# Attention scores from two fp32r parts on row halves in place of three bf16 parts on 72 rows

**Profiler page.** How to read it: one execution, slowest core, us unless ns; L and a number is a source line. 1 busy time by engine, 2 the same in 40 slices (tenths; PEclk the granted TensorE clock), 3 DMA queues, 4 the chain that set the end, 5 groups by cost and what they waited for, 6 DMA issues and landing times.

```text
span 978.9 us, 18148 instructions
## 1 busy us (share of the span) xinstructions
PE 953.3 (97%) x5212; PEld 361.5 (37%) x5212; DVE 794.0 (81%) x1493; ACT 660.0 (67%) x1363; POOL 159.9 (16%) x496
## 2 busy tenths in 40 slices
PE   6999989999999999999999999999999999998998
PEld 4666643333333333333333333333333333232565
DVE  5788799888888888888888888888888888871565
ACT  3565534777777777777777777777777777778442
POOL 7243320111111111111111111111111112111130
PEclk8999987999999999999999999999999999999999
DMA  3213220000000000000000000000000000000011
GB/s 95 68 47 109 68 66 20 19 20 20 20 20 20 20 19 19 19 20 24 22 23 22 19 19 19 19 19 19 19 19 19 19 19 20 1 2 1 22 32 33
DMA packets 28661, 26.78 MB, mean 27 GB/s; under 512 B 4048, under 2 KB 21712, under 8 KB 28624
## 3 DMA queue, kind: packets, MB, share of 16 engines
q1 hardware_dynamic: 27936, 25.73, 8.5%
q10 hardware_dynamic: 688, 0.59, 0.2%
HBM read 19.10 MB, written 6.82 MB: 26 GB/s over the span
## 4 chain that ended last, share of the span: by engine, by line
PE 90%; ACT 4%; DVE 4%; issue 1%; POOL 1%; DMA 0%; ACTq 0%; DVEq 0%
PE bank L943 26%; PE bank L931 24%; PE bank L899 22%; PE bank L850 4%; PE bank L839 3%; PE bank L840 3%; PE bank L963 2%; DVE mx L738 2%; ACT x_hat L497 1%; ACT probs L595 1%; PE bank L828 1%; PE bank L875 1%; PE bank L864 1%; PE bank L952 1%; PE bank L867 1%
## 5 line engine op out<-in xcount | busy, mean ns | idle before, releaser
L738 DVE TENSOR_REDUCE mx<-bank 128x1 f32<-128x512 f32 x1024 | 635.3, 683 | 96.8 <-PE bank L899 92.9
L595 ACT ACTIVATE probs<-bank 128x512 f32<-128x512 f32 x1024 | 535.0, 602 | 178.7 <-PE bank L931 178.5
L899 PE MATMUL bank<-k_op,q_op 96*128 96x512 bf16 x1024 | 393.7, 387 | 3.5 <-DVE mx L738 3.5
L931 PE MATMUL bank<-q_op,k_op 99*128 99x512 bf16 x1024 | 387.4, 382 | 3.4 <-ACT probs L595 3.4
L943 PE MATMUL bank<-probs,v 128*32 128x512 f32 x2048 | 272.7, 605 | 0.1
L931 PEld LDWEIGHTS bank<-q_op,k_op 99*128 99x128 bf16 x1024 | 99.2, 98 | 266.4 <-ACT probs L595 162.2
L899 PEld LDWEIGHTS bank<-k_op,q_op 96*128 96x128 bf16 x1024 | 100.3, 98 | 117.5 <-DVE mx L738 55.5
L651 DVE SCALAR_TENSOR_TENSOR gated<-th,bank 128x512 f32<-128x512 f32 x48 | 34.9, 728 | 51.4 <-ACT th L523 51.1
L943 PEld LDWEIGHTS bank<-probs,v 128*32 128x32 f32 x2048 | 40.3, 108 | 91.5 <-ACT probs L595 89.0
L523 ACT ACTIVATE th<-bank 128x512 f32<-128x512 f32 x48 | 28.6, 595 | 47.3 <-PE bank L840 47.1
L430 POOL TENSOR_TENSOR r_mix<-r_sum,omw 128x16 f32<-128x16 f32 x32 | 7.1, 223 | 300.3 <-DVE r_sum L768 300.3
(11 more groups left out here) (90 smaller groups left out, 485.1 us busy)
## 6 DMA issues: line engine op xcount, KB each, us to landing
q_op<-q_spill SPq DMA_DIRECT2D x64, 144.0 KB
k_op<-k_spill SPq DMA_DIRECT2D x96, 48.0 KB
q_spill<-q_p SPq DMA_DIRECT2D x8, 384.0 KB, 2.9
x_n<-x SPq DMA_DIRECT2D x8, 256.0 KB, 2.9
x_r<-x SPq DMA_DIRECT2D x8, 256.0 KB, 3.3
out<-out_c SPq DMA_DIRECT2D x8, 256.0 KB, 2.3
k_spill<-k_p SPq DMA_DIRECT2D x8, 192.0 KB, 3.2
q_op<-m_rows SPq DMA_DIRECT2D x32, 12.0 KB
```

What stands on the lines that cost most here:

```text
L595: act.activation(probs[:, i % 2, q, :], t_b[(4 * i + q) % 3][:, :], ACT.Exp, scale=SM_SCALE).then_inc(p_ready, 1)
L738: dve.tensor_reduce(mx[:, par, q // 2, st, q % 2:q % 2 + 1], a_b[n % 3][:, :], AX.X, ALU.max).then_inc(a_used, 1)
L899: mm(a_b[idx % 3][:, :], q_op[0:MAXROW, slot, g, P * st:P * st + P], k_op[0:MAXROW, slot, 512 * half:512 * half + 512], start=True, stop=T ...
L931: mm(t_b[idx % 3][:, :], k_op[0:MAXROW + PARTS, u, P * i:P * i + P], q_op[0:MAXROW + PARTS, u, g, 512 * half:512 * half + 512], start=True ...
```

**Starting point.**

| | us |
|---|---|
| time, median of 3 runs (lowest to highest) | 982.08 (981.74 to 982.34) |
| span of the profiled execution (the page gives no other time of it) | 978.9 |
| TensorE busy | 953.3 (97%) |
| TensorE weight loads (overlap its products) | 361.5 (37%) |
| VectorE busy | 794.0 (81%) |
| ScalarE busy | 660.0 (67%) |
| GpSimd busy | 159.9 (16%) |

**Reference program.**

```python
x = x + 0.5 * ffn(layernorm(x), w_gate, w_up, w_down)   # hidden 384, silu(gate) * up, int weights / 127
x = x + attn(layernorm(x), Wq, Wk, Wv, memory, memory_norm, memory_weight)
x = x + 0.5 * ffn(layernorm(x), w_gate, w_up, w_down)

def attn(x, ...):                       # 16 query heads of 8, 8 key/value heads, two query heads per key head
    q, k, v = x @ Wq, x @ Wk, x @ Wv
    scores = einsum('bsnd,btnd->bnst', q4, k4) / sqrt(8)      # 1024 x 1024 for each head
    a_dot = einsum('bnst,btnd->bsnd', softmax(scores), v4)
    a_mem = (elu(q) @ memory) / (elu(q) @ memory_norm)
    w = sigmoid(memory_weight)
    return a_dot * (1 - w) + a_mem * w
```

**Modification.** q and k are each split into two parts, the first rounded to fp32r and the second the rest in fp32r; four products of parts over 32 rows replace nine over 72. One row more holds the ones and zeros for the maximum product (33 rows), and three more the negated maxima (36 rows). The first query head of a pair lies on partitions 0 to 63, the second on 64 to 127, with the keys loaded to both halves. `quarter` and `other_quarter` set which head a product belongs to, so that a score product and the maximum product behind it are of different heads, and thus halves. The third parts and their operations on ScalarE and VectorE go; the spilled parts and the loaded operands are 4 bytes an element; the maxima are brought in by two transfers for each pair.

```diff
-PARTS = 3
+PARTS = 2
+MPARTS = 3
 QROWS = PARTS * PARTS * DH
-MAXROW = 96
-ZROW = QROWS // 32 * 32
+MAXROW = QROWS + 1
+HALF = P // GROUP
...
-        q_op = sb("q_op", [P, SLOTS, GROUP, S], bf16)
-        k_op = sb("k_op", [P, SLOTS, S], bf16)
+        q_op = sb("q_op", [P, SLOTS, S], f32r)
+        k_op = sb("k_op", [P, SLOTS, S], f32r)
...
+        def quarter(q):
+            return q % GROUP, q // GROUP
+        def other_quarter(q):
+            return GROUP - 1 - q % GROUP, q // GROUP
...
                 for g in range(GROUP):
                     v = q_spill[bass.ds(J * (GROUP * DH) + g * DH, DH), :, :]
-                    sp.dma_start(q_op[0:QROWS, slot, g, :],
+                    sp.dma_start(q_op[HALF * g:HALF * g + QROWS, slot, :].bitcast(f32),
...
-                for a in range(PARTS):
-                    v = k_spill[bass.ds(J * DH, DH), a, :]
-                    sp.dma_start(k_op[R * a:R * a + R, slot, :],
+                    for a in range(PARTS):
+                        v = k_spill[bass.ds(J * DH, DH), a, :]
+                        sp.dma_start(k_op[HALF * g + R * a:HALF * g + R * a + R, slot, :].bitcast(f32),
...
-                act.activation(q_p[:, h, 0, :], q_b[:, :], ACT.Copy).then_inc(q1_done, 1)
+                act.activation(q_p[:, h, 0, :].bitcast(f32r), q_b[:, :], ACT.Copy).then_inc(q1_done, 1)
...
-                act.wait_ge(q_res, at(2, pair, h + 1))
-                act.activation(q_p[:, h, 1, :], q_r[:, :], ACT.Copy).then_inc(q2_done, 1)
-                act.wait_ge(k_res, at(2, pair, h + 1))
-                act.activation(k_p[:, h, 1, :], k_r[:, :], ACT.Copy).then_inc(k2_done, 1)
...
-                dve.tensor_tensor(q_r[:, :], q_b[:, :], q_p[:, h, 0, :], ALU.subtract).then_inc(q_res, 1)
+                dve.tensor_tensor(q_p[:, h, 1, :].bitcast(f32r), q_b[:, :], q_p[:, h, 0, :], ALU.subtract
+                                  ).then_inc(q2_done, 1)
...
-                dve.wait_ge(q2_done, at(2, pair, h + 1))
-                dve.tensor_tensor(q_p[:, h, 2, :], q_r[:, :], q_p[:, h, 1, :], ALU.subtract).then_inc(q3_done, 1)
-                dve.wait_ge(k2_done, at(2, pair, h + 1))
-                dve.tensor_tensor(k_p[:, h, 2, :], k_r[:, :], k_p[:, h, 1, :], ALU.subtract).then_inc(k3_done, 1)
...
-                dve.tensor_reduce(mx[:, par, q // 2, st, q % 2:q % 2 + 1], a_b[n % 3][:, :], AX.X, ALU.max
+                g, half = other_quarter(q)
+                dve.tensor_reduce(mx[:, par, g, st, half:half + 1], a_b[n % 3][:, :], AX.X, ALU.max
...
-                g, half = q // 2, q % 2
-                mm(a_b[idx % 3][:, :], q_op[0:MAXROW, slot, g, P * st:P * st + P],
-                   k_op[0:MAXROW, slot, 512 * half:512 * half + 512], start=True, stop=True).then_inc(a_ready, 1)
+                g, half = other_quarter(q)
+                rows = slice(HALF * g, HALF * g + MAXROW)
+                mm(a_b[idx % 3][:, :], q_op[rows, slot, P * st:P * st + P],
+                   k_op[rows, slot, 512 * half:512 * half + 512], start=True, stop=True).then_inc(a_ready, 1)
...
-                g, half = q // 2, q % 2
-                mm(t_b[idx % 3][:, :], k_op[0:MAXROW + PARTS, u, P * i:P * i + P],
-                   q_op[0:MAXROW + PARTS, u, g, 512 * half:512 * half + 512], start=True, stop=True
+                g, half = quarter(q)
+                rows = slice(HALF * g, HALF * g + MAXROW + MPARTS)
+                mm(t_b[idx % 3][:, :], k_op[rows, u, P * i:P * i + P],
+                   q_op[rows, u, 512 * half:512 * half + 512], start=True, stop=True
                    ).then_inc(t_ready, 1)
```

More of the change, by code:

```diff
@@ L45 @@
 VPAD = 32
-MCOLS = GROUP * PARTS * TILES
+MCOLS = GROUP * MPARTS * TILES
 def build(nc, x, wq, wk, wv, memory, memory_norm, memory_weight, wg_t, wu_t, wd_t, out):
-    f32, bf16, i32 = mybir.dt.float32, mybir.dt.bfloat16, mybir.dt.int32
+    f32, bf16, i32, f32r = mybir.dt.float32, mybir.dt.bfloat16, mybir.dt.int32, mybir.dt.float32r
     ALU, ACT, AX = mybir.AluOpType, mybir.ActivationFunctionType, mybir.AxisListType
-    q_spill = nc.dram_tensor("q_spill", [PAIRS * GROUP * DH, PARTS, S], bf16, kind="Internal").ap()
-    k_spill = nc.dram_tensor("k_spill", [PAIRS * DH, PARTS, S], bf16, kind="Internal").ap()
+    q_spill = nc.dram_tensor("q_spill", [PAIRS * GROUP * DH, PARTS, S], f32, kind="Internal").ap()
+    k_spill = nc.dram_tensor("k_spill", [PAIRS * DH, PARTS, S], f32, kind="Internal").ap()
     x_rows = x.rearrange("b (t p) d -> p (b t) d", p=P)
@@ L100, in build @@
         xn_t = sb("xn_t", [P, CH])
-        q_p = sb("q_p", [P, 2, PARTS, CH], bf16)
-        k_p = sb("k_p", [KV, 2, PARTS, CH], bf16)
-        q_r, k_r = sb("q_r", [P, CH]), sb("k_r", [KV, CH])
+        q_p = sb("q_p", [P, 2, PARTS, CH])
+        k_p = sb("k_p", [KV, 2, PARTS, CH])
         q_neg, q_exp, q_elu = sb("q_neg", [P, CH]), sb("q_exp", [P, CH]), sb("q_elu", [P, CH])
@@ L114, in build @@
         m_neg, m_res = sb("m_neg", [P, GROUP, TILES]), sb("m_res", [P, GROUP, TILES])
-        m_parts = sb("m_parts", [P, 2, PARTS, GROUP, TILES], bf16)
-        m_rows = sb("m_rows", [MCOLS, 2, P], bf16)
+        m_parts = sb("m_parts", [P, 2, GROUP, MPARTS, TILES], bf16)
+        m_rows = sb("m_rows", [MCOLS, 2, P])
         probs = sb("probs", [P, 2, 2 * GROUP, 512])
@@ L149, in build @@
         q_ps, k_ps, v_ps, v_sb = sem("q_ps"), sem("k_ps"), sem("v_ps"), sem("v_sb")
-        q1_done, q_res, q2_done, q3_done = sem("q1_done"), sem("q_res"), sem("q2_done"), sem("q3_done")
-        k1_done, k_res, k2_done, k3_done = sem("k1_done"), sem("k_res"), sem("k2_done"), sem("k3_done")
+        q1_done, q2_done, k1_done, k2_done = sem("q1_done"), sem("q2_done"), sem("k1_done"), sem("k2_done")
         q_min, q_expd, q_elud, am_ps = sem("q_min"), sem("q_expd"), sem("q_elud"), sem("am_ps")
@@ L164, in build @@
         AHEAD_CHUNK = {0: (0, 0), 1: (0, 1), 3: (1, 0)}
-        LOADS = GROUP + PARTS
+        LOADS = GROUP + GROUP * PARTS
         block = ctx.enter_context(nc.Block())
@@ L251, in load_pair @@
                     v = q_spill[bass.ds(J * (GROUP * DH) + g * DH, DH), :, :]
-                    sp.dma_start(q_op[0:QROWS, slot, g, :],
+                    sp.dma_start(q_op[HALF * g:HALF * g + QROWS, slot, :].bitcast(f32),
                                  bass.AP(v.tensor, v.offset, [[0, PARTS], [S, R], [1, S]])).then_inc(loaded[slot], 16)
-                for a in range(PARTS):
-                    v = k_spill[bass.ds(J * DH, DH), a, :]
-                    sp.dma_start(k_op[R * a:R * a + R, slot, :],
-                                 bass.AP(v.tensor, v.offset, [[PARTS * S, DH], [0, PARTS], [1, S]])
-                                 ).then_inc(loaded[slot], 16)
+                    for a in range(PARTS):
+                        v = k_spill[bass.ds(J * DH, DH), a, :]
+                        sp.dma_start(k_op[HALF * g + R * a:HALF * g + R * a + R, slot, :].bitcast(f32),
+                                     bass.AP(v.tensor, v.offset, [[PARTS * S, DH], [0, PARTS], [1, S]])
+                                     ).then_inc(loaded[slot], 16)
             def spill(pair, h):
-                sp.wait_ge(q3_done, at(2, pair, h + 1))
+                sp.wait_ge(q2_done, at(2, pair, h + 1))
                 sp.dma_start(q_spill[bass.ds(pair * P, P), :, h * CH:(h + 1) * CH],
                              q_p[:, h, :, :]).then_inc(spilled[h], 16)
-                sp.wait_ge(k3_done, at(2, pair, h + 1))
+                sp.wait_ge(k2_done, at(2, pair, h + 1))
                 sp.dma_start(k_spill[bass.ds(pair * KV, KV), :, h * CH:(h + 1) * CH],
@@ L293, in _ @@
                 if c == CHUNKS - 2:
-                    sp.wait_ge(op_set, 3)
+                    sp.wait_ge(op_set, 2)
                     for h in range(2):
@@ L306, in m_to_operand @@
                 sp.wait_ge(m_sb, at(1, K, 1))
-                sp.dma_start(q_op[MAXROW:MAXROW + PARTS, slot, :, :].rearrange("a g (t p) -> a (g t) p", p=P),
-                             m_rows[:, par, :]).then_inc(m_in, 16)
+                for g in range(GROUP):
+                    sp.dma_start(q_op[HALF * g + MAXROW:HALF * g + MAXROW + MPARTS, slot, :].bitcast(f32)
+                                 .rearrange("a (t p) -> a t p", p=P),
+                                 m_rows[MPARTS * TILES * g:MPARTS * TILES * (g + 1), par, :]).then_inc(m_in, 16)
             m_to_operand(0, 0, 0)
@@ L340, in constant_rows @@
             def constant_rows():
-                pool.memset(q_op[:, :, :, :], 0.0).then_inc(op_set, 1)
+                pool.memset(q_op[:, :, :].bitcast(f32), 0.0).then_inc(op_set, 1)
+                pool.memset(k_op[:, :, :].bitcast(f32), 1.0).then_inc(op_set, 1)
                 pool.wait_ge(op_set, 2)
-                pool.memset(k_op[MAXROW:P, :, :], 1.0).then_inc(op_set, 1)
-                pool.wait_ge(op_set, 3)
             for h in range(2):
@@ L409, in split_max @@
                 wait_alone(pool, m_split, at(5, K, 1))
```

(43 more changed lines are left out.)

**Effect.** Run time went up by 2.5%.

The kernel became slower: 1,004.34 us median (1,000.78 to 1,013.42) against 981.97 us (four executions; the 982.08 us ahead was the median of three), a ratio of 1.0246 (95% interval 1.0199 to 1.0293). Its spread is wider than before's 981.74 to 982.34, and its four executions differ in their mean granted TensorE clock, 0.907 to 0.925.

A forecast was written before the change was run, and what follows sets the result against it. The prediction took TensorE to bound steady attention before the change and VectorE, at 2.48 us a round, after it. Savings of 85 us in attention and 2 us in projection gave 982 - 87 = 895 us, range 872 to 965.

The forecast's parts named there:

- The two halves run side by side, a pair at 0.22 to 0.32 us: TensorE in attention: score and maximum product overlap on different row halves, giving a round of 2.0 to 2.4 us.
- products of 0.54 us even in pairs: Strongest way to slower: fp32r products take 0.54 us even paired, round 3.26 us, near 1,085 us; chance of slower 0.11.
- weight loads one after the other: TensorE in attention: exposed loads of both halves come in turn; pairs 0.4 us, round 2.7 us, about 945 us; no own chance.
- VectorE's 2.48 us become the limit: Attention round: VectorE's four maxima of 0.62 us bound it in place of TensorE, saving 85 us of at most 96.
- three banks keep it fed during the weighted values: Attention round: three score banks should keep VectorE supplied while TensorE does the weighted values; no separate size.
- The clock stays full: TensorE in attention: an unstated assumption of the sum that the granted clock does not fall; no size or chance given.
- Fewer residual operations save 2 us: Projection stage: fewer residual operations may give another 2 us.
- larger loads stay hidden: Operand loads: the larger transfers cost no time, at a DMA share of 0.06 in steady attention.

**Why the prediction was wrong.**

The prediction forecast 895 us; 1,004.34 us were measured. The main cause of the slowdown is TensorE's clock. The products on 33 and 36 rows left it at 1.2 GHz for about 130 us of attention, where a round (eight products and one set of weighted values) took 4.20 us and not 2.74; with the rows filled up with zeros to 61 and 64, and no other edit, the kernel took 960.29 us, 44 us less than the changed kernel and 20 us less than the one before.

- *The two halves run side by side, a pair at 0.22 to 0.32 us.* Mechanism and size hold: the two products of a pair start together, the second pair follows at 0.34 us and the third at 0.23, 0.29 us on the mean, where two products took 0.44 us before. The fourth pair waits, and that belongs to the next step. With score and maximum product on the same half again, a round took 2.94 us and not 2.74. The prediction's ways to slower, products of 0.54 us even in pairs or weight loads one after the other, did not happen. (Its 0.54 us is busy time divided by count, 51.7/96; those records overlap, and their mean is 0.62 us.)
- *VectorE's 2.48 us become the limit; three banks keep it fed during the weighted values.* This step failed. Between two sets of weighted values TensorE issues four score and four maximum products, and each kind has three banks. The fourth score product waits until the first exponential has emptied its bank, and the fourth maximum product waits for the first maximum; the weighted values, 1.0 us, stand behind both. The round is 0.44 us for the first product, 0.61 for its exponential, 0.62 for the last pair and 1.00 for the values, 2.73 us with the issue between, and no engine is full. That a product waits for the work of three products before was known of the kernel; the prediction did not walk a round with it. Cutting the first exponential and the first maximum to half their columns together (with filled rows) brought the round to 2.48 us and the time to 899.26 us; cutting the second ones by as much left 2.73 us and 959.91 us. Cutting the first exponential alone (956.59 us) changed almost nothing, since the chain through VectorE is as long. That the shortened round equals four whole maxima of 0.62 us is chance: one of its maxima was halved, and VectorE was busy 347.28 of 400 us. So at the full clock the change was worth about 21 us over attention, not 85. The Trainium skill, "TensorEngine Tiling (Array Packing)", section "PSUM Bottleneck", says that tiling speeds up TensorE and not the emptying of PSUM. The trace agrees: the maximum stayed at 0.62 us and the exponential at 0.52.
- *The clock stays full.* This step failed too, and it turned a gain into a loss. The sum took it over from the steady rows of the kernel before, which show 1.00, and no rival of the prediction named it. Ahead of attention the clock is low in all three kernels (0.50 from 140 to 150 us before, after and with filled rows); what differs is when it rises. Before the change it was 1.00 from 160 us on, with filled rows from 173 us on; in the kernel after it stayed at 0.50 over the first 42 us of attention, while TensorE was busy 42.00 us of them. It fell to about 0.5 again from 823 to 895 us and from 912 us to the end of attention. Just ahead of the fall at 823 us TensorE had been idle for 0.68 us behind VectorE; in the kernel with filled rows idle times as long (0.68 us behind ScalarE at 818 us, 0.67 behind VectorE at 831 us) left the clock full. Waits do not explain the first stretch: with the weighted values issued earlier TensorE was busy 138.96 of 140 us at a clock of 0.50. The Trainium skill, "TensorE: Matmul & The Clock Gate", section "Loop structure matters more than you think", says that the loop nest decides whether matmuls stay warm, and gives dense, back-to-back ones as the good case. These rows differ: the products left no gap in the records of 42.00 us, and the clock stayed at 0.50.
- *Fewer residual operations save 2 us; larger loads stay hidden.* The first score product came at 157.6 us, not 158.5 (at 153.7 us with filled rows), and the DMA share in steady attention rose only from 0.06 to 0.08. Neither matters.

The account, from the profiles, in us: the first score product came 0.9 earlier; from the first to the last score product attention took 770.3 and not 747.1, 23.2 more (the prediction took some 700 for it); what lies behind took 76.0 and not 73.3, 2.6 more. Together +24.9, as the spans grew from 978.9 to 1,003.8. The 23.2 of attention can be estimated from its two causes. At the full clock 548 maxima in 400 us became 564: for 32 pairs of 32 maxima, 1024 x (400/548 - 400/564) = 21 less. At the half clock about 41 + 72 + 16 = 129 us, taken as rounds of 4.20 in place of 2.74, give 129 x (1 - 2.74/4.20) = 45 more. That is +24.

What stays open: that rows of zeros cure the clock is shown, but how rows, busy time and short idle times together make it fall or keep it low is not. With the same 33 and 36 rows, but score and maximum on the same half, the profiled execution had the low clock at the start of attention and near its end, and not from 823 to 895 us.

**What to carry to other kernels.**

Before taking a gain from an engine that becomes less busy, walk one round with its buffers: if a batch issues one product more than there are banks, that product waits for the first product's reader, and the batch's length is a chain that no busy share shows. When products are cut to fewer rows, look at the granted clock of each stage after, and not of the steady one alone; rows of zeros cost the round nothing here (2.74 us with and without them at the full clock) and were worth 44 us. To test a chain, shorten its own link and, as a control, an equal amount of work beside it; and look for a second chain of the same length when the first cut changes nothing.

**What the runs showed of the hardware.**

TensorE can stay at 1.2 GHz while its records fill the time: 42.00 us busy of 42.00 at a clock of 0.50 with products on 33 and 36 rows. With 61 and 64 rows, most of them zeros, the clock was full from 173 us on.

Two fp32r products on different 64-row halves can start within 10 ns of each other (the first pair of a round, both at 306.43 us); the second pair followed at 0.34 us and the third at 0.23 us, about the 0.22 us at which single bf16 products on 96 and 99 rows followed each other. At the full clock an fp32r product loaded its weights in 0.18 us, with 33 and 36 rows as with 61 and 64; the bf16 ones took 0.10 us.
